# One Trainium2 kernel, attention plus experts: the output projection moved to the head of its round, the work behind it one round later

**Profile.** The page is one execution under the profiler, slowest core; times in us unless marked ns, Lnnn a source line. Parts: engine busy times, 40 slices in busy tenths (PEclk is TensorE's granted clock), DMA queues, the critical chain, the costliest instruction groups (busy, mean ns, idle before and its releaser), DMA issues.

```text
span 1523.9 us, 22889 instructions; the slowest of 8 cores (1493.3 to 1523.9 us)
## 1 busy us (share of the span) xinstructions
PE 1269.8 (83%) x7240; PEld 656.6 (43%) x7240; DVE 623.2 (41%) x1185; ACT 661.0 (43%) x1034; POOL 263.6 (17%) x587
## 2 busy tenths in 40 slices
PE   4998899999989997777775398999698996988694
PEld 1333444444444443322332265564364644563451
DVE  6235777777777778504565103030110203030211
ACT  1222777777787777873333132240130503240310
POOL 3122333333233332110111000010000101010000
PEclk9999999999999999889797599999899998999897
DMA  9996999999999999999329799999999999999940
GB/s 150 124 111 93 118 119 114 111 115 109 115 111 115 111 108 141 182 149 188 107 81 144 169 220 225 251 222 245 199 247 231 219 213 208 256 232 253 206 109 18
DMA packets 31848, 245.34 MB, mean 161 GB/s; under 512 B 4824, under 2 KB 4952, under 8 KB 15712
## 3 DMA queue, kind: packets, MB, share of 16 engines
q0 software_dynamic: 21264, 163.66, 73.6%
q1 hardware_dynamic: 10448, 79.89, 17.1%
HBM read 369.35 MB, written 81.84 MB: 296 GB/s over the span
## 4 chain that ended last, share of the span: by engine, by line
PE 43%; issue 4%; another core or an unknown queue 2%; DVE 2%; ACT 1%; DMA 1%; DVEq 0%; POOL 0%; SPq 0%; ACTq 0%; POOLq 0%
PE ps_all L876 18%; PE ps_all L859 17%; PE ps_all L824 5%; PE ps_all L789 1%; PE ps_all L821 1%; DVE arena L1027 1%; DMA arena<-xs 1%; PE ps_all L869 1%; ACT arena L949 1%; DMA xs<-arena 1%; ACT arena L958 0%; DVE arena L982 0%; DVE arena L1080 0%; ACT arena L938 0%
## 5 line engine op out<-in xcount | busy, mean ns | idle before, releaser
L603 DVE TENSOR_REDUCE arena<-ps_all 128x1 f32<-128x512 f32 (+1 forms) x512 | 334.9, 672 | 152.8 <-PE ps_all L441 110.6
L958 ACT ACTIVATE arena<-ps_all,arena 128x320 bf16<-128x320 f32 x256 | 135.0, 527 | 439.3 <-PE ps_all L859 438.3
L582 ACT ACTIVATE arena<-ps_all 128x1024 bf16<-128x1024 f32 x320 | 278.0, 892 | 106.2 <-PE ps_all L466 103.9
L859 PE MATMUL ps_all<-arena 128*128 128x256 bf16 (+1 forms) x2048 | 271.6, 295 | 60.6 <-issue 34.1
L876 PE MATMUL ps_all<-arena 128*128 128x512 bf16 x1280 | 279.5, 381 | 6.8 <-DMA arena<-w 6.8
L859 PEld LDWEIGHTS ps_all<-arena 128*128 128x128 bf16 x2048 | 198.3, 101 | 135.0 <-issue 65.4
L441 PE MATMUL ps_all<-arena 128*128 128x512 bf16 (+3 forms) x640 | 210.8, 348 | 43.3 <-DVE arena L603 34.5
L876 PEld LDWEIGHTS ps_all<-arena 128*128 128x128 bf16 x1280 | 124.8, 98 | 160.9 <-issue 13.2
L466 PE MATMUL ps_all<-arena 128*128 128x512 bf16 (+3 forms) x640 | 173.1, 353 | 16.2 <-ACT arena L582 16.1
L413 PE MATMUL ps_all<-arena 128*128 128x512 bf16 x512 | 138.6, 385 | 32.4 <-DMA arena<-xt 15.1
L482 PE MATMUL ps_all<-arena 128*128 128x512 bf16 (+3 forms) x640 | 153.6, 357 | 0.2
(11 more groups left out here) (126 smaller groups left out, 996.7 us busy)
## 6 DMA issues: line engine op xcount, KB each, us to landing
arena<-w POOLq DMA_DIRECT2D x37, 2048.0 KB, 45.7
wcb<-w POOLq DMA_DIRECT2D x54, 1024.0 KB, 38.2
arena<-wcb SPq DMA_DIRECT2D x27, 2048.0 KB, 24.9
arena<-xs SPq DMA_DIRECT2D x8, 1028.0 KB, 20.5
arena<-x SPq DMA_DIRECT2D x16, 512.0 KB, 29.9
xs<-arena SPq DMA_DIRECT2D x8, 514.0 KB, 25.9
arena<-wqk POOLq DMA_DIRECT2D x8, 512.0 KB, 35.4
arena<-xt POOLq DMA_DIRECT2D x4, 1024.0 KB, 28.6
```

The lines of the kernel that those rows point to most:

```text
L582: a.activation(PT[s % NPT][:, 0:w], ps_st[s % 2][:, 0:w], AF.Exp, bias=0.0, scale=1.0).then_inc(s_ex, 1)
L603: v.reduce_max(MX[gg % 2][:, j, 1 - h, p:p + 1], ps_s[n % 2][:, 0:w], AX.X).then_inc(s_sr, 1)
L859: ii = t.matmul(work_f32(w)[:, 0:cols], ring8(n)[:, dc, (fc % 8) * 128:(fc % 8 + 1) * 128], XTe[:, dc, 0:cols], start=(dc == 0), stop=(dc ...
L958: a.activation(hT[:, fc, :], work_f32(w)[:, 0:CAP], AF.Relu, bias=b1s[:, e, fc:fc + 1], scale=1.0).then_inc(s_wev, 1)
```

**Timings so far.**

| what | value |
|---|---|
| median of 3 runs (lowest to highest) | 1527.81 us (1515.77 to 1539.12) |
| the profiled execution: its time, its span on the slowest core | 1525.41 us, 1523.9 us |
| spans of the 8 cores | 1493.3 to 1523.9 us |
| PE, DVE, ACT busy over the span | 83%, 41%, 43% |
| first projection (L824) starts | 692.3 us |
| cast (L1027) of tile 1 starts; of tile 14 | 713.47 us; 822.05 us |
| last scatter (L718) is issued; the first expert's L859 begins | 835.53 us; 864.38 us |
| granted TensorE clock, 730 to 764 us | 0.70 |
| granted TensorE clock, 764 to 821 us | 0.88 |
| granted TensorE clock, 865 to 1508 us | 0.95 |
| DMA share, 764 to 821 us; 865 to 1508 us | 0.48; 0.93 |

**Computes.**

```python
def attn(x):                       # 16 heads of 64, causal, D = 1024
    q, k, v = (einsum('bsd,hda->bhsa', x, W) + b for W, b in ((Wq, bq), (Wk, bk), (Wv, bv)))
    scores = where(causal, einsum('bhsa,bhta->bhst', q, k) / 8, -1e5)
    z = einsum('bhst,bhta->bhsa', softmax(scores), v)
    return einsum('bsha,had->bsd', z, Wo) + bo
def moe(x):                        # top-1 of 8 experts, F = 4096
    probs = softmax(x @ w_router)
    e = argmax(probs)
    return probs[e] * (relu(x @ w1[e] + b1[e]) @ w2[e] + b2[e])     # per token
x = layernorm(x + attn(x))         # x: 8 x 2048 x 1024, float32
x = layernorm(x + moe(x))
```

**Change tried.** PE's round runs from 0 to NTC+3, begins with the projection of tile i and then transposes tile i-2. Logits are those of tile i-3, the prefix that of tile i-4. ACT copies the transposes of tile i-2 where it copied those of i-1, and takes the exponential of tile i-3. DVE routes tile i-3 and places tile i-4. The cast and its place in DVE's round stay. No operation is added or removed.

```diff
@@ tensor
-            for i in range(NTC + 3):
+            for i in range(NTC + 4):
+                if i < NTC:
+                    if i >= 2:
+                        t.wait_ge(s_s1, i - 1)
+                    for half in range(2):
+                        sl = ps_o[i % 2][:, half * 512:(half + 1) * 512]
+                        t.matmul(sl, ones_row[:, :], bo_row[:, half * 512:(half + 1) * 512],
+                                 start=True, stop=False)
+                        for c in range(NHC):
+                            ii = t.matmul(sl, ZT[:, c, i * 128:(i + 1) * 128],
+                                          Wo_bf[:, c, half * 512:(half + 1) * 512],
+                                          start=False, stop=(c == NHC - 1))
+                    ii.then_inc(s_omm, 1)
                 k = i - 2
                 if 0 <= k < NTC:
                     t.wait_ge(s_xb, k + 1)
...
                         transposed(k, xb1[:, k % 2, :])
-                if i < NTC:
-                    if i >= 2:
-                        t.wait_ge(s_s1, i - 1)
...
-                    ii.then_inc(s_omm, 1)
+                k = i - 3
                 if 0 <= k < NTC:
                     t.wait_ge(s_wev, k + 1)
...
-                if i >= 3:
-                    prefix(i - 3)
+                if i >= 4:
+                    prefix(i - 4)
@@ scalar
-            for i in range(NTC + 2):
+            for i in range(NTC + 3):
                 if i < NTC:
                     rstd_of(i)
-                if 1 <= i <= NTC:
-                    k = i - 1
+                if 2 <= i <= NTC + 1:
+                    k = i - 2
                     a.wait_ge(s_work, k + 1)
...
-                if i >= 2:
-                    a.wait_ge(s_ls, i - 1)
-                    a.activation(lsub[:, i - 2, :], lsub[:, i - 2, :], AF.Exp, bias=0.0, scale=1.0,
-                                 accum_out=sumexp[:, i - 2:i - 1]).then_inc(s_ex1, 1)
+                if i >= 3:
+                    a.wait_ge(s_ls, i - 2)
+                    a.activation(lsub[:, i - 3, :], lsub[:, i - 3, :], AF.Exp, bias=0.0, scale=1.0,
+                                 accum_out=sumexp[:, i - 3:i - 2]).then_inc(s_ex1, 1)
@@ vector
-            for i in range(NTC + 3):
+            for i in range(NTC + 4):
...
-                if i >= 3:
-                    place(i - 3)
-                if 2 <= i < NTC + 2:
-                    route(i - 2)
+                if i >= 4:
+                    place(i - 4)
+                if 3 <= i < NTC + 3:
+                    route(i - 3)
```

**Effect.** New time over old: 0.9901, so faster.

The changed kernel took 1511.44 us in the median of 13 runs (1506.08 to 1617.8), the kernel before 1528.06 us in 13 runs beside it. The ratio is 0.9901, with a 95% interval of 0.9875 to 0.9926, so about 15 us less. The few executions far above the medians, of either kernel, are those in which one die ran at a lower clock; the ratios leave them out. The profiled execution after has a span of 1512.1 us, on core 4; the slowest core of before was core 7.

The account below looks back on a forecast made before the run. It took a loop through PE and DVE, 7.16 us a round at full clock, to bound the rounds between attention and experts. Savings of 18 us and 3 us, less about 1, make 20 us: 1507 us, range 1490 to 1521.

Parts of the forecast that it names:

- That the round would then be set by DVE and ACT, at about 6.05 us at full clock: Rounds between attention and experts: DVE and ACT, cast to end of scale and shift, about 6.05 us; PE alone 5.6 us.
- That slow-clock rounds would remain, at 8.6 us instead of 10.2: Rounds at a lower clock, between attention and experts: PE sets them, and they fall from 10.2 to 8.6 us.
- 18 us out of 13 rounds: Cast of tile 1 to that of tile 14, 108.6 us before: rounds of both clocks save 18 us together.
- 3 at the start: Start of the rounds: the second projection buffer is filled earlier, which gives 3 us more.
- gave 1 back: End of the rounds: the extra round takes back about 1 us.
- the rival of a clock held low by the denser work: Whole stage: denser PE at lower clock, 13 rounds at 8.6 us or more, 112 us, kernel 1533 us; no separate chance given.
- That the gain would stay, since the experts' loads start by their own progress: Experts after the rounds: weight loads are set off by their own progress, so the gain stays and the kernel takes 1507 us.

**Why the prediction was right, and where its sizes were off.**

**Main cause.** The kernel became faster because PE no longer stands in a loop with DVE's add and cast. Before, a round ran cast, transposes, projection, add, 7.16 us at full clock, with PE idle for 2.02 us in it. After, it takes 5.95 us, and over eight cores the stretch from the first projection to the last scatter's issue fell from 134.3 to 108.7 us. With the new order on PE alone a round took 6.6 us and the kernel was 0.57% faster than before; with the delay of logits and routing alone, on the same chip, a round took 7.16 us again, PE waited 2.02 us again, and the kernel was 0.6% slower. The order is what pays. The delay shortens the round further only on top of it, from 6.6 to 5.95 us, since PE's wait for ACT's copy ahead of the logits falls from 1.50 to 0.78 us. What that is worth in the kernel's time no run shows, since none has the order alone and the whole change on one chip.

**That the round would then be set by DVE and ACT, at about 6.05 us at full clock.** Right: 5.95 us, with the cast released by ACT's scale and shift.

**That slow-clock rounds would remain, at 8.6 us instead of 10.2.** This is the term that was mis-sized. There were none: on all eight cores the granted clock was 1.00 between 715 and 775 us, against 0.91 in the mean before. The forecast took 18 us out of 13 rounds, 3 at the start and gave 1 back, 20 in all. In the mean of the cores it was 22.9, 3.9 and 1.2, together 25.6. Of the 22.9 us, 15.7 are the shorter round at full clock (13 times 7.16 less 5.95) and 7.2 the clock. On the core that had been slowest before, the 13 rounds fell from 108.6 to 77.3 us, 31.3 instead of 18. The sum had a slip as well: 13 rounds of 7.16 and 10.22 us that make 108.6 are eight and five, which saves 17 and not 18. And the trace does not have these two kinds: of the 13 rounds two took 10.2 us, six 8.6 to 8.8 and five 7.1 to 7.3.

Why the clock rose is not shown, since no run changed it by itself. The four kernels in which PE kept its wait for the cast, or 1.5 us for the copy, had a mean clock of 0.91 to 0.94 in those 60 us; the six in which its longest wait in an undisturbed round was 0.8 us were at 0.97 or above. The Trainium skill says in "TensorE: Matmul & The Clock Gate", section "Part 1: The HAM clock gate", that the gate chooses between 1.2 and 2.4 GHz by how busy PE has been of late. The traces agree with the direction, 0.91 to 1.00.

**That the rival of a clock held low by the denser work would make it slower, at 1533 us.** It went the other way: the denser rounds held the full clock.

**That the gain would stay, since the experts' loads start by their own progress.** Right for the experts (655.0 and 656.1 us), wrong for the step ahead of them, which the forecast did not look at. From the last scatter's issue to the load of the sorted rows the cores took 13.1 us before and 23.5 after: 10.4 of the 25.6 us came back there. The scatters and loads are the same, but have less time: the last six scatters were issued within 17 us, behind a 2 MB weight chunk in the same queue, and landed after 17 to 28 us. That the chunk slows the scatter right behind it is shown: in the kernel before, that scatter took 15.0 to 23.5 us, and with the chunk cut to 1/128 it took 4.7 to 7.9. The Trainium skill's page "DMA: Bandwidth & Descriptors", section "Two DMAs through the same engine are not ordered", states that within one queue of one DMA engine descriptors start in order but are pipelined. The jump from 12.9 to 23.2 us between the scatter ahead of the chunk and the one behind it agrees. But the chunk is not the whole of it: issued behind all scatters it left 20.8 us of wait and no gain, and the scatter 0.96 us ahead of it took 24.1 us. How the 10.4 us divide between the chunk and the scatters' own rate stays open, because no run had the chunk away and no pause of DVE.

So the total is partly luck. An over-careful term for the rounds and a missing one for the scatters nearly met: 20 us forecast, about 15 measured (0.99% of 1528). What was right without luck is which loop goes and which one is left.

**What the forecast could not see from one trace.** The gain depends on how quick the transfers are. Tile 15 of the residual goes into the buffer of tile 5 and so waits for that tile's scatter. In the measured pair, on core 4, 42.3 us lay between the issue of its load and its add before (763.6 and 805.9), of which 3.9 were used; after, it was 15.5 us (765.3 and 780.8), of which 8.7 were used. On two other chips scatters and loads took longer, DVE stood 17.7 and 22.7 us waiting for tiles, 16.0 and 18.2 of them for this one, and the same change gave ratios of 0.9958 and 0.9986. With tile 15 in tile 2's buffer, and the weight chunk behind all scatters because it goes over that buffer, the wait for tile 15 was 0.7 us. The kernel was then 0.54% faster than the changed one on the same chip, which is only just clear of the noise.

**What to carry to other kernels.**

In a loop over several engines, find which engine's wait ends last and ask whether the work it waits for belongs to the same round; if PE can begin with work whose inputs are a round old, the sum of the engines' times turns into the largest of them. Then look at what the round's length had been hiding: every buffer that is reused some rounds later loses about that many rounds times what was saved, and every queue that was drained between rounds has less time for the same transfers. Here, on core 4, the slack of the last residual load went from 38 us to 7. About 16 of the 32 us are the shorter way from tile 5's scatter to tile 15's add (47.4 to 31.7 us), 11 the slower landing of that scatter (5.0 to 16.1 us), and 5 the slower load (3.9 to 8.7 us). Judge such a change on more than one chip, since what is left of the slack may be less than the difference between their transfers.

**What was not expected of the hardware.**

- The granted clock in the rounds rose from 0.91 to 1.00 when PE's longest wait in a round went from 2.0 to 0.8 us. On the slowest core of before that was worth as much as the shorter loop (108.6 us from the cast of tile 1 to that of tile 14, less 13 rounds of 7.16, are 15.5 us; 13 times 7.16 less 5.95 are 15.7), in the mean of the cores about half as much, 7.2 us.
- The share of time that the DMA engines were busy rose faster than what they moved: between 730 and 764 us, in the mean of the cores, from 0.43 to 0.78 for 105 and 116 GB/s. No run tells why nearly the same rate kept them busy for longer.
- One chip differed from another in how long the same transfers took: the loads of the last residual tiles landed after 3.6 to 6.7 us (median of each core) in the kernel before on one chip, and after 6.6 to 29.7 us on another, where only a weight chunk was cut. The same change had ratios of 0.9901, 0.9958 and 0.9986 on three chips.
